# Two attention layers and two expert layers on one core: first stage in units of group pair and attention kind

## What was changed

A unit is now a pair of groups and one kind of attention: an even unit has four query heads, two keys and two values of the self attention, an odd one those of the cross attention. There are still 64 units, and each still has six heads to normalise. The host passes query, key and value weights with output rows on the partitions; they are loaded as bf16 (their values are fp8 values), and PE multiplies each with `cen16` (identity minus 1/128), which transposes it and takes the mean over the head out of it; values go through the identity. High and low parts are made from PSUM, for all weights before the first projection. The keys of the cross attention get the same with `cen32`. So heads come out of the projection with mean zero: statistics and normalisation read PSUM directly, GpSimd works out only rstd, the normalisation is a multiplication with a broadcast factor over four and over two heads. Query and key evacuations are one instruction each. The division of the probabilities is moved from DVE to GpSimd. The rounding to the grid is done for a pair of units at once. Transposed probabilities and attention outputs now share one PSUM bank, transposed queries and keys another; the lags change accordingly.

```diff
-        LAG_NORM, LAG_T, LAG_S, LAG_EXP, LAG_PT, LAG_O, LAG_ROUND, LAG_F = 1, 2, 3, 4, 5, 6, 7, 8
+        LAG_NORM, LAG_T, LAG_EXP, LAG_PT, LAG_GRID, LAG_ROUND, LAG_F = 1, 2, 3, 4, 6, 7, 8
...
@@ sync: loads
-                    sp.dma_start(stage[:, n % 3, 0:768], wqkv_in[:, g, k, :]).then_inc(stage_in[n % 3], 16)
...
+            sp.wait_ge(wt_in[2], 16)
+            sp.dma_start(KXT[:, :, :, :], wkx_in).then_inc(kx_in, 16)
+            sp.dma_start(WX[:, 1], wvx_in).then_inc(vx_in, 16)
+            sp.dma_start(X[:, 1:NB, :], x_in[1:NB].rearrange("b p d -> p b d")).then_inc(x_in_s[1], 16)
+            sp.dma_start(CTXT[:, 1:NB], ctxT_in[:, 1:NB]).then_inc(ctx_in_s[1], 16)
...
@@ gpsimd
+            for hp in range(NP):
+                nc.gpsimd.dma_start(WT[:, hp], wqkv_in[:, hp]).then_inc(wt_in[hp], 16)
+            for i in range(4):
+                nc.gpsimd.dma_start(WP[:, 2 * i:2 * i + 2], wproj_in[:, 2 * i:2 * i + 2]).then_inc(wp_in[i], 16)
...
-            def heads(u, r):
...
+            def heads_rstd(u, r):
+                stats = lambda i: st[:, r, :, i]
+                row = lambda i: sm[:, r, i]
                 wait(pool, norm_done, u - 1)
+                pool.wait_ge(stats_done, u + 1)
+                tt(row(0), stats(1), stats(4), ALU.subtract).then_inc(hd_diff, 1)
+                tt(row(1), stats(2), stats(5), ALU.add).then_inc(hd_sums, 1)
+                pool.wait_ge(hd_diff, u + 1)
+                tt(row(2), row(0), row(0), ALU.mult).then_inc(hd_d2, 1)
+                pool.wait_ge(hd_sums, u + 1)
+                tt(row(3), row(1), consts[:, 5, 0:6], ALU.mult).then_inc(hd_scaled, 1)
+                pool.wait_ge(hd_d2, u + 1)
+                tt(row(4), row(2), consts[:, 6, 0:6], ALU.add).then_inc(hd_between, 1)
+                pool.wait_ge(hd_scaled, u + 1)
+                pool.wait_ge(hd_between, u + 1)
+                tt(row(5), row(3), row(4), ALU.add).then_inc(hd_var, 1)
+                pool.wait_ge(hd_var, u + 1)
+                tt(row(HRSTD), row(5), consts[:, 0, 0:6], ALU.pow).then_inc(hd_rstd, 1)
+
+            def probs_norm(u, g):
+                pool.wait_ge(rinv_done, u + 1)
+                nc.gpsimd.tensor_tensor(prob[:, g % 2], prob[:, g % 2],
+                                        rinv[:, g % 2].unsqueeze(2).broadcast_to([P, 4, P]), ALU.mult)\
+                    .then_inc(pn_done, 1)
...
             def step(b, g, kind):
...
+                at, ex = unit(b, g, 0, kind), unit(b, g, LAG_EXP, kind)
+                if ex:
+                    probs_norm(ex[0], ex[1])
                 if at:
-                    heads(at[0], at[1] % 2)
+                    heads_rstd(at[0], at[1] % 2)
                 if kind < 2 and g < 2:
                     batch_rstd(b + 1, g)
...
@@ scalar
+            def split_high(hp, k):
+                for i, cols in enumerate((((0, 0, 512),), ((1, 512, 768), (2, 768, 1024)), ((3, 1024, 1536),))):
+                    act.wait_ge(wc_done, 6 * hp + 3 * k + i + 1)
+                    for t, a, z in cols:
+                        last = nc.scalar.activation(WH[:, hp, k, a:z], PS[:, 3 * k + i, a % 512:a % 512 + z - a],
+                                                    ACT.Identity, scale=wsc[:, t * KD + k:t * KD + k + 1])
+                    last.then_inc(wh_done, 1)
...
+            def evacuate_values(u, g):
+                wait(act, O_done, u - 7)
+                act.wait_ge(KV_done, u + 1)
+                nc.scalar.activation(V[:, g].rearrange("p j d -> p (j d)"), PS[:, 2 * (g % 2) + 1, 256:512],
+                                     ACT.Identity).then_inc(evV_done, 1)
...
             def step(b, g, kind):
...
+                ev, t, ex, o = (unit(b, g, lag, kind) for lag in (0, LAG_T, LAG_EXP, LAG_PT))
                 if o:
-                    out_scale(o[0], o[1])
+                    evacuate_probs(o[0], o[1])
+                if t:
+                    evacuate_queries(t[0], t[1])
                 if ex:
                     exponentials(ex[0], ex[1])
...
                 if ev:
-                    evacuate_projection(ev[0], ev[1])
+                    evacuate_values(ev[0], ev[1])
...
                 if t:
...
+                    evacuate_keys(t[0], t[1])
...
+                if o:
+                    out_scale(o[0], o[1], NP * o[2] + o[1] // 2)
...
@@ vector
             def head_stats(u, g):
-                wait(dve, hstd, u - 1)
-                dve.wait_ge(evP_done, u + 1)
-                for i in range(6):
-                    last = nc.vector.bn_stats(st[:, g % 2, i], raw[:, g % 2, i // 3, (i % 3) * DH:(i % 3 + 1) * DH])
+                wait(dve, hd_rstd, u - 1)
+                dve.wait_ge(P_done, u + 1)
+                for i in range(4):
+                    nc.vector.bn_stats(st[:, g % 2, i], PS[:, 2 * (g % 2), DH * i:DH * i + DH])
+                dve.wait_ge(evV_done, u + 1)
+                for i in range(2):
+                    last = nc.vector.bn_stats(st[:, g % 2, 4 + i], PS[:, 2 * (g % 2) + 1, DH * i:DH * i + DH])
                 last.then_inc(stats_done, 1)
 
             def head_norm(u, g):
                 wait(dve, T_done, u - 1)
-                dve.wait_ge(hstd, u + 1)
-                for i in range(5):
-                    last = nc.vector.tensor_scalar(nrm[:, g % 2, i], raw[:, g % 2, i // 3, (i % 3) * DH:(i % 3 + 1) * DH],
-                                                   sm[:, g % 2, MEAN, i:i + 1], sm[:, g % 2, RSTD, i:i + 1],
-                                                   ALU.subtract, ALU.mult)
+                dve.wait_ge(hd_rstd, u + 1)
+                for bank, i, n in ((0, 0, 4), (1, 4, 2)):
+                    last = nc.vector.tensor_tensor(
+                        nrm[:, g % 2, i:i + n],
+                        PS[:, 2 * (g % 2) + bank, 0:n * DH].rearrange("p (n d) -> p n d", n=n),
+                        sm[:, g % 2, HRSTD, i:i + n].unsqueeze(2).broadcast_to([P, n, DH]), ALU.mult)
                 last.then_inc(norm_done, 1)
...
             prep_stats(0)
-            split_low(0)
             prep_norm1(0)
-            split_low(1)
             prep_norm2(0)
             prep_scale(0)
             prep_round(0)
-            prep_finish(0)
...
+            prep_finish_self(0)
+            prep_finish_cross(0)
+            for hp in range(NP):
+                for k in range(KD):
+                    split_low(hp, k)
...
             def step(b, g, kind):
+                hd, nm, mx = (unit(b, g, lag, kind) for lag in (0, LAG_NORM, LAG_EXP))
+                co = unit(b, g, LAG_ROUND if g % 2 else LAG_GRID, kind)
+                if mx:
+                    maxima(mx[0], mx[1])
...
+                if co:
+                    pair, r = NP * co[2] + co[1] // 2, (co[1] // 2) % 2
+                    if g % 2:
+                        grid_end(pair, r)
+                    else:
+                        grid_start(pair, r)
+                if nm:
+                    head_norm(nm[0], nm[1])
+                if mx:
+                    dve.wait_ge(exp_done, mx[0] + 1)
+                    wait(dve, pn_done, mx[0] - 1)
+                    nc.vector.reciprocal(rinv[:, mx[1] % 2], psum_[:, mx[1] % 2]).then_inc(rinv_done, 1)
+                if hd:
+                    head_stats(hd[0], hd[1])
                 if kind < 2 and g in PREP:
                     PREP[g](b + 1)
...
@@ tensor
+            for hp in range(NP):
+                pe.wait_ge(wt_in[hp], 16)
+                for k in range(KD):
+                    for i in range(3):
+                        wait(pe, wl_done, 6 * (hp - 1) + 3 * k + i + 1)
+                        for j in range(4):
+                            head = 4 * i + j
+                            at = DM * head + P * k
+                            last = mm(PS[:, 3 * k + i, P * j:P * j + P], WT[:, hp, at:at + P],
+                                      ident16[:, :] if head in (6, 7) else cen16[:, :], start=True, stop=True)
+                        last.then_inc(wc_done, 1)
...
+            def project_keys_values(u, g, b):
+                hp, bank = g // 2, 2 * (g % 2) + 1
+                wait(pe, norm_done, u - 1)
+                if isinstance(u, int) and u == 0:
+                    pe.wait_ge(wl_done, 6 * NP)
...
+            def project_queries(u, g):
+                hp, t = g // 2, (0, 3)[g % 2]
+                w0 = (0, 1024)[g % 2]
                 for k in range(KD):
-                    last = mm(pP[:, 1, 256:512], CT[:, k], WX[:, g, k], start=(k == 0), stop=(k == KD - 1))
+                    for W in (WL, WH):
+                        last = mm(PS[:, 2 * (g % 2)], XQ[:, t, k], W[:, hp, k, w0:w0 + 512],
+                                  start=(k == 0 and W is WL), stop=(k == KD - 1 and W is WH))
                 last.then_inc(P_done, 1)
...
             def transpose_probs(u, g):
                 pe.wait_ge(pn_done, u + 1)
-                wait(pe, evPT_done, u)
+                wait(pe, co_y, u)
                 for j in range(4):
```

(92 more changed lines are left out.)

308 lines of the change are left out of this document (130 added, 178 removed).

## The program it belongs to

```python
ln_out = _ln(hidden_states, ln_w, ln_b)          # hidden_states: _layernorm(x)
q  = _ln(_fp8_linear(ln_out, wq,  ...).reshape(b, s, g, hpg, d), qln_w, qln_b)    # g=8 groups, hpg=2, d=128
k  = _ln(_fp8_linear(ln_out, wk,  ...).reshape(b, s, g, d), kln_w, kln_b)
v  =     _fp8_linear(ln_out, wv,  ...).reshape(b, s, g, d)
core = _gqa(q, k, v)                             # softmax(q k / sqrt(d)) v
qx = _ln(_fp8_linear(ln_out, wqx, ...).reshape(b, s, g, hpg, d), qxln_w, qxln_b)
kx, vx = jnp.split(cond @ w_kv_x.T, 2, axis=-1)
kx = _ln(kx.reshape(b, sc, g, d), kxln_w, kxln_b)
xout = _gqa(qx, kx, vx)
catq = _div_clamp_fp8(jnp.concatenate([core, xout], axis=-1), proj_smooth)
return jnp.einsum('bsi,oi->bso', catq, wproj) * (proj_in_scale * proj_w_scale)

x = x + tanh(g_xattn[0]) * layer0(...)           # this layer
x = x + tanh(g_ffn[0])   * top-2 of 8 experts    # then three more layers, not touched by the change
x = x + tanh(g_xattn[1]) * causal cross attention
x = x + tanh(g_ffn[1])   * top-1 experts with a capacity
```

## Baseline

| | us |
|---|---|
| median of three executions | 757.75 |
| profiled execution: time of its own run / span | not listed / 752.0 |
| PE busy, share | 637.4 (85%) |
| DVE busy, share | 530.4 (71%) |
| ACT busy, share | 496.4 (66%) |
| GpSimd busy, share | 305.4 (41%) |

### Its profile

One profiled execution on the slowest core, in us unless ns is written; L12 is line 12 of the kernel. 1 busy time (PEld: TensorE's weight loads), 2 busy tenths in 40 slices (PEclk: granted clock), 3 DMA queues, 4 the chain that ended last, 5 costly groups with the idle time before them and its releaser, 6 DMA issues.

```text
span 752.0 us, 14820 instructions
## 1 busy us (share of the span) xinstructions
PE 637.4 (85%) x4350; PEld 571.0 (76%) x4350; DVE 530.4 (71%) x1667; ACT 496.4 (66%) x1560; POOL 305.4 (41%) x826
## 2 busy tenths in 40 slices
PE   0678999999999999999999966799999874299990
PEld 0677898998988988989989955577777673299990
DVE  4799999999999999999998896664464674000012
ACT  4599998998999998989989977332222561122220
POOL 2654754755646547547535530840010143300004
PEclk9979999999999999999999989699999997599995
DMA  8661000000000000000003120740000650430004
GB/s 276 168 197 37 1 3 0 0 0 0 0 0 0 0 0 0 0 0 0 0 2 113 44 93 8 304 167 0 1 1 1 238 210 1 126 121 18 20 17 120
DMA packets 16265, 42.99 MB, mean 57 GB/s; under 512 B 2128, under 2 KB 9424, under 8 KB 13792
## 3 DMA queue, kind: packets, MB, share of 16 engines
q1 hardware_dynamic: 14880, 38.29, 14.6%
q0 software_dynamic: 1344, 4.20, 2.5%
HBM read 39.86 MB, written 4.72 MB: 59 GB/s over the span
## 4 chain that ended last, share of the span: by engine, by line
DVE 30%; PE 29%; ACT 20%; POOL 9%; issue 8%; DMA 3%; DVEq 0%; POOLq 0%; SPq 0%; ACTq 0%
PE PS L1277 7%; DVE st L818 7%; DVE nrm L825 6%; ACT prob L519 6%; PE PS L1416 5%; PE PS L1295 5%; PE PS L1427 5%; POOL sm L422 3%; ACT cy L559 3%; DVE nmax L812 2%; ACT KT L535 2%; ACT raw L512 2%; ACT QT L527 2%; DMA stage<-wqkv 1%; PE PS L1286 1%
## 5 line engine op out<-in xcount | busy, mean ns | idle before, releaser
L1159 PE MATMUL PS<-WL,XQ 128*128 128x256 f32 (+1 forms) x512 | 129.6, 294 | 16.9 <-DVE CT L797 10.7
L408 POOL TENSOR_TENSOR sm<-st 128x6 f32<-128x6 f32 (+3 forms) x76 | 17.9, 235 | 288.5 <-DVE st L818 147.2
L1159 PE MATMUL PS<-WH,XQ 128*128 128x256 f32 (+1 forms) x512 | 123.3, 283 | 0.0
L1159 PEld LDWEIGHTS PS<-WL,XQ 128*128 128x128 f32 x512 | 99.9, 195 | 20.9 <-DVE CT L797 13.0
L519 ACT ACTIVATE prob<-PS,nmax 128x128 f32<-128x128 f32 x256 | 92.1, 392 | 23.9 <-DVE nmax L812 23.7
L422 POOL TENSOR_TENSOR sm<-sm,consts 128x6 f32<-128x6 f32 (+3 forms) x76 | 99.6, 1310 | 5.9
L1159 PEld LDWEIGHTS PS<-WH,XQ 128*128 128x128 f32 x512 | 100.4, 196 | 0.0
L825 DVE TENSOR_SCALAR nrm<-raw,sm 128x128 f32<-128x128 f32 x320 | 87.9, 341 | 6.9 <-POOL sm L422 5.4
L1187 PE MATMUL PS<-KT,QT 128*128 128x128 f32 x512 | 71.0, 282 | 14.9 <-ACT prob L519 13.7
L818 DVE BATCH_NORM_STATS2 st<-raw 128x6 f32<-128x128 f32 x384 | 79.9, 275 | 3.3 <-ACT V L513 3.3
L559 ACT ACTIVATE cy<-PS,rsm 128x128 bf16<-128x128 f32 x256 | 78.5, 462 | 4.5 <-PE PS L1201 4.5
(11 more groups left out here) (195 smaller groups left out, 1573.9 us busy)
## 6 DMA issues: line engine op xcount, KB each, us to landing
WI<-wiwo SPq DMA_DIRECT2D x8, 1024.0 KB, 8.3
WO<-wiwo SPq DMA_DIRECT2D x8, 1024.0 KB, 10.8
stage<-wqkv SPq DMA_DIRECT2D x16, 384.0 KB, 4.6
W<-w SPq DMA_DIRECT2D x3, 1408.0 KB, 7.3
WX<-wkvx SPq DMA_DIRECT2D x8, 256.0 KB, 4.3
WP<-wproj POOLq DMA_DIRECT2D x4, 512.0 KB, 7.4
ein<-zeros SPq DMA_DIRECT2D x16, 80.0 KB, 1.8
eout<-EO SPq DMA_DIRECT2D x8, 160.0 KB, 2.0
```

The source lines that it names most:

```text
L1159: mm(pP[:, bank, a:a + w1 - w0], XQ[:, t, k], W[:, g, k, w0:w1], start=(k == 0 and W is WL), stop=(k == KD - 1 and W is WH))
```

## Timing with the edit

The edit saved 3.7% of the run time.

The kernel after takes 729.64 us in the median, the kernel before 757.67 us on the same chip: a ratio of 0.9632 [0.9597, 0.9666]. One execution of each kernel (2227.35 us before, 1290.2 us after) was in a far slower state and is left out of the ratio. The forecast was 740 us. The profiled execution has a span of 727.2 us, 24.8 us less than before.

What follows compares the result with a forecast made beforehand. The prediction took a DVE-GpSimd loop of 5.7 us, with DVE overflow 5.95 us per unit, as the bound: 56 x 0.5 = 28 us gained, less 10 us at the start, 18 us faster: 740 us, range 720 to 757.

Steps and rivals of the forecast that it cites:

- The pace after: First stage, up to about 470 us: 5.95 us per unit expected after the change, against 6.45 us before.
- loop of 5.7 us: Per unit in series: head statistics, GpSimd chain, normalisation, reciprocal and 0.3 us of hand-overs come to 5.7 us.
- GpSimd chain: Rstd of the heads on GpSimd: power plus the six short steps before it, about 2.8 us per unit.
- DVE's overflow where the next batch is prepared: DVE's work exceeds the loop where the next batch is prepared, so 5.95 us per unit is expected.
- Normalisation and reciprocal: On DVE in the loop: broadcast normalisation about 1.1 us in place of 1.37 us, reciprocal 0.2 us.
- PE's floor: First stage: PE's busy time alone would allow about 5.6 us per unit, other engines less.
- GpSimd's power: Last step of the GpSimd chain, taken as 1.43 us per unit.
- The division on GpSimd: Division of the probabilities on GpSimd: about 1.3 us per unit, running beside the statistics and just fitting.
- The start: Splitting all weights first, from about 18 us, 4 x 2 DVE pieces of about 2.0 us, delays projections from 19.6 to about 35 us.
- net loss of 10 us: At the start: later projections, partly offset by a first batch at 6 instead of 7 us a unit, lose 10 us.
- wait for tokens: In the first batch: a wait of a few us for the remaining tokens.
- The end: Last units counted like all 56 units behind the first batch: 0.5 us less each, 28 us in total.

## Looking back

### Why the prediction was right in its outcome, and where it was wrong

**The pace after.** The forecast was 5.95 us per unit, from a loop of 5.7 us (head statistics on DVE, rstd on GpSimd, normalisation on DVE) plus overflow where the next batch is prepared. Measured were 47.66/8 = 5.96 us. The loop sets the pace: with 0.69 us of division put back into it on DVE, the kernel took 767.6 us and a unit 0.63 us more, at 84% busy on DVE. Without the power on GpSimd the kernel took 722.4 us, because PE stands close behind.

That the number is so close is in part luck. The trace can be split at the instructions of the loop, and the parts of a unit then add up to its time (mean of a steady batch's eight units, us):

| part of the loop | before | after |
|---|---|---|
| six statistics on DVE | 1.25 | 1.26 |
| their end to GpSimd's first step | 0.09 | 0.20 |
| GpSimd, first step to the end of the power | 3.28 | 3.25 |
| end of the power to the normalisation | 0.34 | 0.16 |
| normalisation on DVE | 1.37 | 1.02 |
| its end to the next statistics | 0.13 | 0.07 |
| sum | 6.46 | 5.96 |

The forecast had the GpSimd chain at 2.8 us, 0.45 us too short, and 0.25 us for DVE's overflow where the next batch is prepared. DVE overflowed by only some 0.06 us per unit (two normalisations of a batch came 0.36 and 0.10 us late). Other waits, for GpSimd and once per batch for ACT's exponentials, came beside it. Normalisation and reciprocal were a little shorter than forecast. The errors cancel.

**The main cause of the gain.** A batch of 8 units (the distance between the residual additions that end two batches) went from 51.7 to 47.7 us, 0.50 us per unit, seven times. By the table, 0.35 us of it is the normalisation: two broadcast multiplications in place of five instructions. 0.18 us is that DVE comes sooner to the normalisation when the power is done; with the division alone left out of the kernel before, this part falls from 0.34 to 0.19 us. The rest nearly cancels.

GpSimd's chain, which lost the mean, did not get shorter on average. In a quiet step it did, from 3.04 us (302.10 to 305.14 us) before to 2.75 us (214.00 to 216.75 us) after. But over the eight units it took 2.95 to 4.07 us before and 2.69 to 4.25 us after, most likely because some of its instructions now take longer beside certain DVE instructions (below).

The shorter loop could be cashed in only because the loads fell with it. In the kernel before, loop and DVE's load end together. In six of eight units the normalisation starts within 0.12 us of the end of the power, and DVE has been busy until then. The end of GpSimd's chain and DVE's instructions beside it, in the kernel before:

```profile
303.71 1.43 POOL L422 TENSOR_TENSOR sm<-sm,consts 128x6 f32<-128x6 f32 x1
```

```profile
304.67 0.68 DVE L832 TENSOR_TENSOR prob<-prob,rinv 128x512 f32<-128x512 f32 x1
305.27 1.37 DVE L825 TENSOR_SCALAR nrm<-raw,sm 128x128 f32<-128x128 f32 x5
```

The power ends at 305.14 us, the division of the probabilities at 305.35 us. So single cuts in the kernel before brought little: with four of PE's sixteen float32r products per unit left out a batch stayed at 51.7 us; without the power it took 51.0 us; without the division 50.6 us, with the loop as the floor; with ACT relieved as well 50.5 us. No single cut was worth more than 1.1 us per batch. The shorter normalisation lies in the loop and in DVE's load, so it lowers both. That the combination of cuts makes the gain is concluded from the single ones; neither the broadcast normalisation alone nor all loads at once with the loop untouched was tried.

**The step that failed: PE's floor.** The prediction had PE's busy time allow about 5.6 us per unit, 0.35 us less than the pace that it forecast. The floor is 5.84 us: without GpSimd's power, with the loop out of the way, a batch still took 46.7 us, nearly all PE in the chain of waits. So the slack is 0.12 us per unit. With keys and values of the self attention as 16 products of 128 columns in place of 8 of 256 the kernel took 749.8 us and a batch 50.1 us. So the wider products were needed for most of the gain, 2.4 of the 4.0 us per batch, though PE alone bound nothing before. In the trace a float32r product with 128 columns starts 0.11 us after the last, one with 256 columns 0.12 us: twice the columns cost almost nothing, with a load of the stationary operand (0.19 us, overlapping) beside each. The Trainium skill, page TensorE: Matmul & The Clock Gate, section Back-to-back issue gap, says that the spacing in a stream is set by both the weight load and the product. The spacings here agree in kind; it gives about 81 ns for a product of 128 columns, and the 0.11 us measured here decide.

**The division on GpSimd.** The forecast was about 1.3 us, from another instruction of that width, and that it just fits beside the statistics. It took 1.04 us, and in six of eight units it did not lengthen the loop. In two units of each batch GpSimd first works out the rstd of the next tokens, the division starts late, and the head chain with it:

```profile
236.63 1.04 POOL L454 TENSOR_TENSOR prob<-prob,rinv 128x512 f32<-128x512 f32 x1
237.63 0.25 POOL L438 TENSOR_TENSOR sm<-st 128x6 f32<-128x6 f32 x1
```

```profile
236.59 0.48 DVE L854 BATCH_NORM_STATS2 st<-PS 128x6 f32<-128x128 f32 x2
```

The statistics end at 237.07 us and the chain starts 0.56 us later in place of 0.08 us. That is the 0.20 us in the table, about 0.12 us per unit.

What the division costs depends on where it stands. In the kernel before, behind GpSimd's chain and so beside the normalisation, the division moved alone cost 39 us (795.1 us). GpSimd's division (1.12 us) and one of DVE's five normalisations (1.07 us in place of 0.33 us) ran side by side, and in all 29 units between 200 and 400 us that normalisation ended 0.08 us after the division. The Trainium skill, page SBUF — State Buffer, section SBUF: two separate sides, says that DVE and GpSimd share a port pair as an exclusive lock that the first holds for its whole instruction, and that only some DVE instructions need it (two SBUF inputs, or a 2-port mode). The trace agrees: the normalisation ends with the division, and in the kernel after the statistics, which read PSUM, are not delayed beside the division (279 ns, against 284 ns where the division is back on DVE).

**GpSimd's power.** Forecast 1.43 us, measured 1.57 us. Two timelines of the kernel after, of GpSimd and then of DVE, show GpSimd instructions that get longer beside certain DVE instructions:

```profile
207.28 1.11 POOL L438 TENSOR_TENSOR sm<-st 128x6 f32<-128x6 f32 x1 [0.17 <-DVE st L854]
...
209.69 1.84 POOL L450 TENSOR_TENSOR sm<-sm,consts 128x6 f32<-128x6 f32 x1
...
214.00 0.20 POOL L438 TENSOR_TENSOR sm<-st 128x6 f32<-128x6 f32 x1
...
215.24 1.51 POOL L450 TENSOR_TENSOR sm<-sm,consts 128x6 f32<-128x6 f32 x1
```

```profile
207.12 1.21 DVE L800 TENSOR_TENSOR qy<-lnT,rsc 128x1024 bf16<-128x1024 f32 x1
...
209.67 0.69 DVE L882 TENSOR_TENSOR CAT<-cy,cm 128x1024 bf16<-128x1024 bf16 x1
```

GpSimd's first small step takes 1.11 us beside a DVE instruction with two SBUF inputs and 0.20 us else, and the power 1.84 us beside another. The grid rounding of a pair at once made the second kind of DVE instruction longer: 0.69 us, 0.41 us before. Between 200 and 400 us the power took 1.84 to 1.85 us in 11 of 34 units, each time beside this instruction alone; but in four units in which it ran beside it and two others the power took 1.32 us. So this is not worked out, and no run tried it alone.

**The start.** The forecast was a first projection at 35 us and a net loss of 10 us. The projection came at 38.8 us, worse than forecast: the low parts took 16.9 us on DVE, near the 16 us forecast, but began at 21.8 us in place of 18 us. But the first batch then ran at 5.6 us per unit (GpSimd's powers from 45.2 to 84.2 us, seven units) where before it took 7.1 us (29.3 to 79.1 us), most likely because no weights are split beside it (not tried alone), and there was no wait for tokens of a few us. The first residual addition came only 5.2 us later, against a net loss of 10 us forecast.

**The end.** The forecast took 0.5 us off each of the last units too. From the seventh to the eighth residual addition it took 33.0 us before and 25.8 us after, 7.2 us less in place of 4.0 us. What in the drain makes the difference was not tried. A gain of 28 us in the units less 10 us at the start, 18 us, was forecast, and the spans differ by 24.8 us: the start cost 4.8 us less than forecast, the seven batches brought 4.7 us more, and 2.7 us were lost behind the stage. The medians differ by 28.0 us, as the profiled execution of the kernel before was some 4 us quicker than its median.

### What to carry to other kernels

Where several engines are all over 93% busy and a loop between two of them is as long as their load, single cuts show almost nothing (0 to 1.1 us of 51.7 us here), and a change that cuts all of them shows the gap to the next floor; measure each floor by leaving work out. Take the parts of a loop as means over a whole period: here a quiet step promised 0.3 us from GpSimd's chain, and the mean gave 0.03 us. Before an operation is moved to a slow engine, look for what stands in series with it and what it will run beside: the same division cost 39 us behind the chain in one arrangement and saved 38 us against its place in the loop in the other.

### What the runs showed of the hardware

A power on GpSimd over 128x6 elements takes 1.32 to 1.85 us in the kernel after, a multiplication in its place 0.20 us at best and 0.24 us in the median: the operation, not the size, costs the time. A short GpSimd instruction of 0.20 us can take 1.11 us beside a DVE instruction with two SBUF inputs, and a DVE normalisation of 0.33 us can take 1.07 us beside a GpSimd division of 1.12 us. DVE statistics that read PSUM take 0.28 us beside such a division and without it.
